# Edge stage without barriers, and a last layer begun inside the attention's last set: a four-layer graph network on one core

### Which function is being tuned?

```python
def _L1_gnn_ref(h, ...):                      # layer 1: edge network and a gated update
    m_in = jnp.concatenate([h[src], edge_attr], axis=1)
    m = jax.nn.relu(m_in @ W1.T + b1) @ W2.T + b2
    agg = jax.ops.segment_sum(m, dst, num_segments=h.shape[0])
    gi = agg @ W_ih.T + b_ih
    gh = h @ W_hh.T + b_hh
    ...                                       # r, z, n of a GRU, then h + bn(h_new)
def _L2_gnn_ref(x, ...):                      # layer 2: softmax over each node's edges, 8 heads
    ...
    out = jax.ops.segment_sum(alpha[:, :, None] * vs, src, num_segments=n)
def _L3_gnn_ref(x, wc, wn, bias, edge_index): # layer 3
    alpha = x @ wc
    beta = x @ wn
    sums = jax.ops.segment_sum(beta[dst], src, num_segments=x.shape[0])
    counts = ...                              # edges of each node
    return alpha + sums / counts[:, None] + bias
x = _layernorm(x + _L0_gnn_ref(x, edge_index, L0_gnn_weight, L0_gnn_bias))
x = _layernorm(x + _L1_gnn_ref(x, edge_index, edge_attr_128, ...))
x = _layernorm(x + _L2_gnn_ref(x, batch0, edge_index, L2_gnn_W))
x = _layernorm(x + _L3_gnn_ref(x, L3_gnn_wc, L3_gnn_wn, L3_gnn_bias, edge_index))
```

### What was edited?

At the start of the edges, the attribute loads of the first 6 visits are issued right behind layer 0's products, ahead of the eight parameter vectors, which now follow one in each of the first eight turns of six visits. w2 is loaded before layer 0 ends, and ACT and DVE split it ahead of the edges, where POOL and DVE did so behind them. The row of in-degrees (nine small matmuls) is made within layer 0. At the end of the edges the barrier goes: a count that DVE raises takes its place, and PE turns only five of the eight blocks of sums before it begins with w2, the other three between the products. In the attention, POOL adds each finished set to the residual except those of the last head, whose two sets DVE adds. The barrier behind the attention goes; norm and turning of the first blocks begin while the last set's products are still to be made. The load of the turned counts waits for the last probabilities and no longer for that barrier. In the last layer, of DVE's three additions to a block two are done before the neighbour sums are there, one after.

```diff
                     sp.dma_start(ct_dram[i], ct_out[:, i % 4, :]).then_inc(s_ct[i % 4], 16)
+                if i == NB - 1:
+                    sp.wait_ge(s_cnt, 16)
+                    sp.dma_start(w2_s, w2_t.rearrange("(k p) n -> p k n", p=P)).then_inc(s_w2, 16)
...
-            sp.wait_ge(phase, 4)
-            for dest, vec in ((mean_s, run_mean), (var_s, run_var), (bn_a, gamma), (bn_b, beta), (brz_s, bih[0:2 * D]),
-                              (bhh_rz, bhh[0:2 * D]), (bin_s, bih[2 * D:3 * D]), (bhn_s, bhh[2 * D:3 * D])):
-                if dest is mean_s:
+            sp.wait_ge(l0_mm, NB)
+            for u in range(SLOTS):
+                attr_load(u, u)
+            late = ((mean_s, run_mean), (var_s, run_var), (bn_a, gamma), (bn_b, beta), (brz_s, bih[0:2 * D]),
+                    (bhh_rz, bhh[0:2 * D]), (bin_s, bih[2 * D:3 * D]), (bhn_s, bhh[2 * D:3 * D]))
+
+            def edge_round(r):
+                if not isinstance(r, int):
+                    for u in range(SLOTS):
+                        sp.wait_ge(attr_split, r * NV + u + 1)
+                        attr_load(u, u)
+
+                def loads(turn, last):
+                    if not last:
+                        for u in range(SLOTS):
+                            v = turn * SLOTS + u
+                            sp.wait_ge(attr_split, r * NV + v + (1 + SLOTS))
+                            sp.dma_start(attr_s[:, u, :], attr_t[:, bass.ds((v + SLOTS) * (SUPER * P), SUPER * P)])\
+                              .then_inc(s_attr[u], 16)
+                if isinstance(r, int):
+                    sp.wait_ge(phase, 4)
                     for u in range(4):
                         sp.wait_ge(s_ct[u], 32)
-                sp.dma_start(dest, vec.partition_broadcast(P)).then_inc(s_late, 16)
-            sp.dma_start(w2_s, w2_t.rearrange("(k p) n -> p k n", p=P)).then_inc(s_w2, 16)
...
+                    for turn, (dest, vec) in enumerate(late):
+                        loads(turn, False)
+                        sp.dma_start(dest, vec.partition_broadcast(P)).then_inc(s_late, 16)
+                    with sp.Fori(len(late), FULL - 1) as turn:
+                        loads(turn, False)
+                else:
+                    visits(sp, loads)
+                    sp.wait_ge(edge_tables_set, r * 2 + 2)
+                    sp.sem_inc(spacer, 1)
             rounds(sp, edge_round, 1, NB)
-            sp.wait_ge(phase, 8)
+            sp.wait_ge(edge_tables_set, 2)
...
-            sp.wait_ge(phase, 16)
+            sp.wait_ge(s_prob, H * NB)
             for i in range(NB):
-                sp.dma_start(ct[:, i, :], ct_dram[i]).then_inc(s_tback, 16)
+                sp.dma_start(ct[:, i, :], ct_dram[i]).then_inc(s_cback, 16)
...
             rounds(pool, gather_round, 1, NB)
-
-            pool.wait_ge(s_w2, 16)
-            for k in range(KD):
-                pool.tensor_copy(w2_hi[k][:], w2_s[:, k, :]).then_inc(w2_half, 1)
-            end_phase(pool, 3)
+            pool.wait_ge(edge_tables_set, 2)
...
+            def summed_sets(sets):
+
+                for n in sets:
+                    pool.wait_ge(s_att, n + 1)
+                    b, f = slice(n % 2 * 4, n % 2 * 4 + 4), slice(n // 2 * DH, (n // 2 + 1) * DH)
+                    done = half_done(pool.tensor_tensor(xn[:, b, f], xn[:, b, f], att[:, b, f], ALU.add))
+                return done
+            summed_sets(range(2 * H - 5))
             pool.wait_ge(s_wcn, 32)
             pool.wait_ge(s_mm, (H - 1) * NB)
             split(wn_s, wn_hi, wn_lo)
-            end_phase(pool, 5)
             split(wc_s, wc_hi, wc_lo)
+            sums_done.append(summed_sets(range(2 * H - 5, 2 * H - 2)))
...
             act.activation(w1e_hi[:], w1e_s, ACT.Copy).then_inc(w1e_half, 1)
+            act.wait_ge(s_w2, 16)
+            for k in (1, 2, 3, 0):
+                if k == 0:
+                    act.wait_ge(s_pw[3], 32)
+                act.activation(w2_hi[k][:], w2_s[:, k, :], ACT.Copy).then_inc(w2_half, 1)
...
-            end_phase(act, 3)
+            act.wait_ge(s_late, 8 * 16)
+            act.activation(var_s, var_s, ACT.Sqrt, bias=eps_s[:, 0:1]).then_inc(bn_std, 1)
             for b in range(NB):
                 turned(NB + b, agg_hi, b % 2)
-            act.wait_ge(s_late, 8 * 16)
...
                 act.wait_ge(s_qk[n], 64)
-            for u in range(U + 7):
+            for u in range(U + 2):
+                if u == U + 1:
+                    turned_out(U // 4 - 2)
+                    act.activation(root[:, 0:1], eps_s[:], ACT.Sqrt).then_inc(root_set, 1)
                 if 2 <= u < U + 2:
                     prob_out(u - 2)
                 if u < U:
                     exps(u)
                 if u >= 10 and u % 4 == 2:
                     turned_out((u - 10) // 4)
-            end_phase(act, 5)
...
+                    if n == NB - 1:
+                        pe.wait_ge(y_set, NB)
+                        pe.wait_ge(wide_set, 1)
+                        pe.matmul(ps[:, 0, 0:1], ones[:], wide_n[:], start=True, stop=True).then_inc(wide_mm, 1)
+                        for b in range(NB):
+                            mm = pe.matmul(ps[:, 2 + b // 4, (b % 4) * P:(b % 4 + 1) * P], indeg[:, b:b + 1].broadcast_to([P, P]),
+                                           ident[:], start=True, stop=True)
+                            if b % 4 == 3:
+                                mm.then_inc(row_mm, 1)
...
+            pe.wait_ge(row_out, 2)
+            pe.wait_ge(wide_done, 1)
...
             rounds(pe, edge_round, 1, NB)
-            end_phase(pe, 3)
-
-            for b in range(NB):
+            pe.wait_ge(edge_tables_set, 2)
+
+            def turn_agg(b):
                 if b >= 2:
...
+            for b in range(KD + 1):
+                turn_agg(b)
             pe.wait_ge(w2_split, KD)
             for g in range(2 * KD):
                 c, m = g // KD, g % KD
                 pe.wait_ge(agg_out_t, 4 * c + 4)
                 if g >= 4:
                     pe.wait_ge(mt_out, g - 3)
-                if g == 3:
-                    pe.wait_ge(wide_done, 1)
                 f, n = slice(m * P, (m + 1) * P), slice(c * 512, (c + 1) * 512)
                 for k in range(KD):
-                    mm = three_passes(pe, ps[:, 4 + g % 4, :], k, w2_hi[k][:, f], w2_lo[:, k, f], agg_hi[:, k, n],
+                    mm = three_passes(pe, ps[:, 2 + g % 4, :], k, w2_hi[k][:, f], w2_lo[:, k, f], agg_hi[:, k, n],
                                       agg_lo[:, k, n], start=(k == 0), stop=(k == KD - 1))
                 mm.then_inc(mt_mm, 1)
+                if g + KD + 1 < NB:
+                    turn_agg(g + KD + 1)
...
-            end_phase(pe, 5)
-
+                if u == U:
+                    turn_back(U // 4 - 2)
+
+            def turn_third(i):
+                pe.wait_ge(x_set, 2 * NB + i + 1)
+                if i >= 2:
+                    pe.wait_ge(x3_out, i - 1)
+                turn_block(3 * NB + i, xn, i % 2)
+
+            def neighbours(n):
...
+            pe.wait_ge(s_low, U)
+            turn_third(0)
+            weigh(U // 4 - 1, 1)
+            turn_third(1)
+            turn_back(U // 4 - 1)
             pe.wait_ge(w_split, 3 * KD)
-            for i in range(NB + 2):
-                if i < NB:
-                    pe.wait_ge(x_set, 2 * NB + i + 1)
-                    if i >= 2:
-                        pe.wait_ge(x3_out, i - 1)
-                    turn_block(3 * NB + i, xn, i % 2)
-                if i >= 2:
-                    n = i - 2
-                    pe.wait_ge(x3_out, n + 1)
-                    if n >= 2:
-                        pe.wait_ge(bet_split, n - 1)
-                    s = slice(n * P, (n + 1) * P)
-                    for k in range(KD):
-                        mm = three_passes(pe, ps[:, 2 + n % 2, :], k, x3_hi[:, k, s], x3_lo[:, k, s], wn_hi[k][:], wn_lo[:, k, :],
-                                          start=(k == 0), stop=(k == KD - 1))
-                    mm.then_inc(bet_mm, 1)
+            neighbours(0)
+            for i in range(2, NB):
+                turn_third(i)
+                neighbours(i - 1)
+            neighbours(NB - 1)
...
+            for n, k in enumerate((1, 2, 3, 0)):
+                dve.wait_ge(w2_half, n + 1)
+                dve.tensor_tensor(w2_lo[:, k, :], w2_s[:, k, :], w2_hi[k][:].bitcast(F32), ALU.subtract).then_inc(w2_split, 1)
+            dve.wait_ge(w2_split, KD)
...
+                    if closes:
+                        dve.sem_inc(edge_tables_set, 1)
...
-                final = dve.value_load(win_i[0:1, NV - 1:NV], min_val=0, max_val=WINS - 1)
-                flush(NV - 1, final + 1)
                 dve.wait_ge(edge_hot, r * NV + NV)
                 dve.sem_inc(spacer, 1)
                 dve.tensor_scalar(rel[:], rel[:], open_s[:, 1:2], None, ALU.add).then_inc(edge_tables_set, 1)
-                dve.wait_ge(edge_tables_set, r + 1)
```

(180 more changed lines are left out.)

23 lines of the change are left out of this document (6 added, 17 removed).

### What does the profiler show before the change?

How to read it: one execution, slowest core, us unless ns; L and a number is a source line. 1 busy time by engine, 2 the same in 40 slices (tenths; PEclk the granted TensorE clock), 3 DMA queues, 4 the chain that set the end, 5 groups by cost and what they waited for, 6 DMA issues and landing times.

```text
span 1066.4 us, 17500 instructions
## 1 busy us (share of the span) xinstructions
PE 964.7 (90%) x4706; PEld 729.4 (68%) x4707; DVE 784.6 (74%) x1441; ACT 612.2 (57%) x964; POOL 395.7 (37%) x397
## 2 busy tenths in 40 slices
PE   6676995599999999999799999999989999995997
PEld 2343773487777777777586788888867777774885
DVE  4785953499988998998753777683278888897565
ACT  2366531599888889898524033243477777772410
POOL 1343103577777777777432312142000000033160
PEclk9776998799999999999969999999999999997999
DMA  7002415888888888888342000029573222204001
GB/s 276 1 2 112 178 70 192 278 254 261 260 261 263 255 264 262 257 260 257 113 178 99 1 1 1 1 99 341 172 187 71 61 60 61 60 2 158 1 30 49
DMA packets 62578, 152.11 MB, mean 143 GB/s; under 512 B 8240, under 2 KB 25392, under 8 KB 62256
## 3 DMA queue, kind: packets, MB, share of 16 engines
q1 hardware_dynamic: 41392, 82.08, 23.9%
q0 software_dynamic: 21120, 69.22, 21.1%
HBM read 130.30 MB, written 20.97 MB: 142 GB/s over the span
## 4 chain that ended last, share of the span: by engine, by line
PE 61%; POOL 14%; DVE 8%; issue 8%; ACT 4%; DMA 3%; SPq 1%; DVEq 0%; ACTq 0%; POOLq 0%
POOL arena L518 14%; PE ps L327 7%; PE ps L329 7%; PE ps L328 7%; PE ps L1074 6%; PE ps L1086 6%; PE ps L1107 5%; PE ps L1095 5%; PE ps L929 4%; PE ps L832 3%; PE ps L944 3%; DVE arena L1314 2%; DMA arena<-in_attr_t_dram 2%; PE ps L1172 1%; PE ps L1165 1%
## 5 line engine op out<-in xcount | busy, mean ns | idle before, releaser
L518 POOL DMA_INDIRECT arena<-messages_dram,src_i x264 | 254.0, 962 | 147.4 <-issue 135.8
L1440 DVE SCALAR_TENSOR_TENSOR msg_lo<-ps,msg_hi 128x1024 fp32r<-128x1024 f32 x132 | 161.5, 1223 | 9.1 <-ACT msg_hi L684 2.7
L675 ACT ACTIVATE ps<-arena 128x1024 f32<-128x1024 f32 x132 | 135.7, 1028 | 30.8 <-DMA arena<-messages_dram,src_i 17.3
L684 ACT ACTIVATE msg_hi<-ps 128x1024 fp32r<-128x1024 f32 x132 | 134.0, 1015 | 2.5 <-PE ps L929 2.4
L929 PE MATMUL ps<-w1e_hi,attr_hi 128*128 128x512 f32 x264 | 108.6, 411 | 28.3 <-ACT ps L675 26.3
L944 PE MATMUL ps<-msg_hi,oh_edge 128*128 128x512 f32 x264 | 104.6, 396 | 3.2 <-DVE msg_lo L1440 2.0
L929 PE MATMUL ps<-w1e_lo,attr_hi 128*128 128x512 f32 x264 | 103.8, 393 | 0.0
L929 PE MATMUL ps<-w1e_hi,attr_lo 128*128 128x512 f32 x264 | 103.8, 393 | 0.0
L944 PE MATMUL ps<-msg_lo,oh_edge 128*128 128x512 f32 x264 | 103.0, 390 | 0.0
L1561 DVE CUSTOM_DVE_ANT_0 arena<-ps,arena 128x1024 f32<-128x1024 f32 x64 | 78.2, 1222 | 25.5 <-PE ps L1086 19.0
L775 ACT ACTIVATE arena<-ps 128x512 f32<-128x512 f32 x128 | 69.6, 598 | 46.3 <-PE ps L1095 46.2
(11 more groups left out here) (296 smaller groups left out, 2032.4 us busy)
## 6 DMA issues: line engine op xcount, KB each, us to landing
arena<-in_attr_t_dram SPq DMA_DIRECT2D x132, 128.0 KB, 3.9
queries_keys_dram<-stage SPq DMA_DIRECT2D x16, 512.0 KB, 4.9
k_h<-queries_keys_dram SPq DMA_DIRECT2D x16, 512.0 KB, 6.8
arena<-messages_dram,src_i POOLq DMA_INDIRECT x264, 4.1
counts_dram<-arena SPq DMA_DIRECT2D x1, 4096.0 KB, 11.1
turned_counts_dram<-arena SPq DMA_DIRECT2D x8, 512.0 KB, 2.6
arena<-counts_dram SPq DMA_DIRECT2D x1, 4096.0 KB, 15.2
q_h<-queries_keys_dram SPq DMA_DIRECT2D x16, 256.0 KB, 5.2
```

Of the source, the lines that this page charges most:

```text
L518: pool.indirect_dma_start(out=gath[:, u, j * D:(j + 1) * D], out_offset=None, in_=p_dram, in_offset=bass.IndirectOffsetOnAxis(ap=src_i[:, ...
L675: act.activation(pair(u), gath[:, u % SLOTS, :], ACT.Copy).then_inc(seeded, 1)
L684: act.activation(msg_hi[:, u % PAIRS, :], pair(u), ACT.Relu).then_inc(hi_set, 1)
L1440: dve.scalar_tensor_tensor(msg_lo[:, u % PAIRS, :], pair(u), 0.0, msg_hi[:, u % PAIRS, :].bitcast(F32), ALU.max, ALU.subtract).then_inc(lo ...
```

### What were the times without the change?

| what | before |
|---|---|
| time, median of 3 runs | 1064.22 us (1063.69 to 1068.73) |
| the profiled execution | 1068.54 us, span 1066.4 us |
| PE busy | 964.7 us, 90% |
| DVE busy | 784.6 us, 74% |
| ACT busy | 612.2 us, 57% |
| POOL busy | 395.7 us, 37% |
| chain that ended last | PE 61%, POOL 14%, DVE 8%, issue 8%, ACT 4%, DMA 3% |

### What was predicted before the run?

The prediction took the edge stage as bound by POOL's gather issue and summed four places on the chain less a loss: 10 + 5 + 12 + 1.4 - 1 = 27.4 us, so 1064.2 becomes 1037 us, 1027 to 1047 in 8 cases of 10.

### Faster or slower?

Change in run time: -2.1%.

The changed kernel took 1043.51 us (median of 4 runs, 1041.54 to 1044.15) beside 1065.59 us before: ratio 0.9785, 95% interval 0.977 to 0.9799, so 22.9 us less by the ratio; the two medians are 22.1 us apart. The forecast was 1037 us.

The account below looks back on a forecast made before the run.

Parts of the forecast that it names:

- the start of the edges: Edge stage's front: attributes loaded early let the gather stream run through from the same start; 11 us less, 10 taken.
- the end of the edges: Behind the edges: in-degree row leaves PE's path, barrier shrinks, w2 starts after five turned blocks; 5 us in all.
- the last layer: From DVE's last probabilities to the first wn product: first block's work runs beside the last set; gain 12 us.
- the tail: End of the last layer: two additions of 0.70 us leave it; 1.4 us less.
- the attention's loss: In the attention: POOL's 14 sums and the wc split run beside a busy DVE; 1 us lost.
- the 11 us that were to stay: Before the first wn product: one summed set by POOL, one by DVE, one norm and turning remain; about 11 us.
- 23 us before the change: Old stretch from DVE's last probabilities at 959.36 to the first wn product at 982.50, taken as 23 us.
- The blocks behind that product: Last layer after the first wn product: the eight blocks follow at PE's pace as before.
- the pitch of the gathers: Edge stage: 264 gathers of 0.946 us, each with 0.30 us of issue, make a stream of about 329 us.
- the allowance of 1 us: Ahead of the edges: 10 of 11 us taken, as the w2 split and in-degree row now stand there.
- the prediction gave the barrier 1.5: Behind the edges: the barrier's 2.84 us was to shrink by some 1.5 us.
- the 32 us of its rival: In the attention: POOL slows DVE by 0.5 us in each of 64 units, giving 1069 us; slower given 0.02.

### Why the time fell by 22.9 us and not by 27.4

The main cause is the last layer begun inside the attention's last set. That part alone, put into the kernel before, gave 13.5 us by its ratio (1054.05 us beside 1066.98, 12.9 us between the medians), where the whole change gave 22.9. PE's first product with wn came 21.7 us behind DVE's last probabilities and now comes 11.1 us behind them.

The time was forecast to fall by 27.4 us. In the profiled pair the start of the edges gave 3.2 us (forecast 10), their end 7.5 (forecast 5), the last layer with its tail and the attention's loss 13.0 (forecast 12.4). The total came out as near as it did in part because the misses have different signs, which is luck.

- **The last layer, forecast 12 us plus 1.4 in the tail less 1 in the attention.** The mechanism was right: drain, barrier, sum and norm of the first block left PE's path, and the 11 us that were to stay behind the last probabilities measured 11.1. The gain there was 10.5 us and not 12, because the prediction counted 23 us before the change from 959.36 us, the end of an earlier instruction of that kind. In the kernel before, the last one and the first wn product are

```profile
960.51 1.23 DVE L1568 SCALAR_TENSOR_TENSOR arena<-arena 128x1024 f32<-128x1024 f32 x1 [1.16 <-ACT arena L767]
982.16 0.77 PE L327 MATMUL ps<-wn_hi,x_hi 128*128 128x512 f32 x1
```

which is 21.7 us. The blocks behind that product, forecast to run as before, gave 1.4 us more until the neighbour sums, as PE's granted clock there has a mean of 1.00 and had 0.93 before. That the two add up to the 12 is luck. The end gave 1.6 us, and 0.5 us was given back in the attention. The lines of DVE show the tail: before, three instructions stood between PE's last product and the statistics,

```profile
1059.40 0.75 DVE L1620 SCALAR_TENSOR_TENSOR arena<-ps,r_out,arena 128x512 f32<-128x512 f32 x1 [2.57 <-PE ps L1172]
1060.18 0.69 DVE L1622 TENSOR_TENSOR arena<-arena,b_s 128x512 f32<-128x512 f32 x1
1060.91 0.69 DVE L1623 TENSOR_TENSOR arena<-arena,ps 128x512 f32<-128x512 f32 x1
1061.63 0.69 DVE L1188 BATCH_NORM_STATS2 stats<-arena 128x6 f32<-128x512 f32 x1
```

and one after the change:

```profile
1037.04 0.75 DVE L1701 SCALAR_TENSOR_TENSOR arena<-ps,r_out,arena 128x512 f32<-128x512 f32 x1 [1.43 <-PE ps L1226]
1037.83 0.69 DVE L1242 BATCH_NORM_STATS2 stats<-arena 128x6 f32<-128x512 f32 x1
```

- **What in it works.** With only the sums moved to POOL, and the barrier kept, the kernel gained 3.0 us (1063.49 us beside 1066.62); with the overlap and the sums left to DVE it took 1044.77 us, within the noise of the full change. So the overlap carries the gain, together with what moved along with it. Two such things were not separated. PE turns two blocks and not three ahead of the first wn product. And POOL splits wc within the last head, where it did so from 969.56 to 978.3 us, beside the first norms: three of DVE's instructions on the chain took 1.13, 1.64 and 1.60 us there, and 0.68, 0.68 and 0.55 us once POOL was done. An estimate from these rows is that up to 2.5 of the 10.5 us are due to the earlier split.

The overlap also moves the load of ACT's square-root table off the first block's norm. Before, the chain ran through all of it between the statistics and the deviation; after the change it starts while the last set's products are still to come, and 0.96 us of it (at 952.96) are still on the chain, so the rows do not show that it is saved. The load in the kernel before is

```profile
971.74 1.28 ACT L574 ACT_TABLE_LOAD   x1 [3.31 <-DVE mv L1189]
```

The Trainium skill (ScalarE: Activation LUTs, What ACT_TABLE_LOAD costs) gives about 1283 ns for one, and the traces agree with 1.28 us.

- **The start of the edges, forecast 10 us.** The mechanism was right, as the stream of gathers no longer stops for the first attributes, but two terms of the sum were mis-sized. First the pitch of the gathers: I took the median of 0.946 us and 0.30 of issue, 1.25 us, which gives 329 us. But 264 gathers last 264 times the mean, and the mean of one was 962 ns before and 965 ns after, as some take up to 1.19 us. The stream was 333.9 us. With only the attribute loads put ahead it was 333.1 us, where it had been 340.5, and the kernel was 7.6 us faster. Second the allowance of 1 us for what now stands ahead of the edges: the in-degree row on PE delays layer 0's last message, which was evicted at 173.5 instead of 171.2. DVE's wait for PE ahead of that message grew from 2.03 to 4.09 us, so the row is 2.06 us of the 2.3. With the row put back behind the edges, message and gather came at 171.6 and 176.3 instead of 173.5 and 178.8. The first gather started 5.3 us behind the message and not 4.6, but in two other kernels with the row in layer 0 it was 4.7, so this 0.7 us is not the row's and can be chance. In the profiled pair the start gave 6.6 - 3.0 - 0.4 = 3.2 us to the copy of the last window.

- **The end of the edges, forecast 5 us.** The profiled pair has 7.5 us. Some 1.5 of these are chance, since three other kernels with the old code there took 40.5 to 40.7 us and not 42.1, and one other kernel with the new code took 35.5 and not 34.6. So the gain is 5 to 6 us and the forecast sum held, but not its terms. Between the copy of the last window and the first turning, 5.0 us became 0.9: 4.1 us, where the prediction gave the barrier 1.5 by the 2.84 us of one line of the chain. From there to the first product with w2, 14.2 us became 7.7, as the row and three turned blocks left; of this 3.0 us came back behind it, where three turnings now stand between the products. With the barrier put back, the first turning came 5.6 us behind the window's copy, and w2's end 2.5 to 3.4 us later. The time of that kernel, 1045.38 us, is 0.5 us from the full change by the ratios and does not confirm even that size, so what the barrier alone costs stays open. With the row behind the edges the kernel took 1043.3 us, the same as the full change: what its move gave back here (2 to 3 us) it took at the front.

- **The feared slowing of the attention by POOL.** Of the 1 us that the prediction allowed, 0.5 us came in the profiled pair, and nothing like the 32 us of its rival. From w2's end to the last probabilities the time was 390.2 us before, 390.2 with POOL's sums alone, 390.2 with the overlap and the sums left to DVE, and 390.7 to 391.1 in the four kernels in which POOL both makes the sums and splits wc there. POOL was idle for over 10 us ahead of each of the sums before the splits.

### What carries over to other kernels?

A stage that issues one instruction after another hundreds of times is costed by the mean of its rows, first to last start, and not by the median: here the difference was 5 us of 334. A barrier is costed from the last useful instruction ahead of it to the first behind it, in both kernels (5.0 and 0.9 us here), and not by the one line of the chain that bears its name; what is left of this at the end of the stage can be less. Work moved ahead of the last result that a long stage waits for delays the whole stage, here by 2 us for nine small matmuls, and can cost there what it saves elsewhere. A stretch is counted between the starts of named instructions on the timeline, before and after, and not from where a piece of the chain ends.

### What did the runs show of the hardware?

DVE and POOL lengthen each other's instructions in some places. In the last head of the changed kernel POOL makes the low parts of wn and wc:

```profile
924.17 8.08 POOL L520 TENSOR_TENSOR wn_lo<-arena,wn_hi 128x512 fp32r<-128x512 f32 x4
...
934.45 8.02 POOL L520 TENSOR_TENSOR wc_lo<-arena,wc_hi 128x512 fp32r<-128x512 f32 x4
```

Each of these takes 2.0 us, where a subtraction of the same form took 1.29 us at 539.55 us (the low parts of whh), beside DVE instructions of which each takes one operand from PSUM. On DVE, one and the same instruction is short in one place and long in another:

```profile
936.63 1.22 DVE L1627 SCALAR_TENSOR_TENSOR arena<-arena 128x1024 f32<-128x1024 f32 x1
...
939.06 2.26 DVE L1627 SCALAR_TENSOR_TENSOR arena<-arena 128x1024 f32<-128x1024 f32 x1
```

The eight instructions of this line that start from 921.68 to 942.40 us took 1.49, 2.29, 1.21, 1.21, 1.55, 1.22, 2.26 and 1.21 us: four are untouched beside a busy POOL, and four wait for up to 1.07 us, which is not a general slowing. The Trainium skill (SBUF — State Buffer, SBUF: two separate sides) says that a DVE instruction with two SBUF inputs and a GpSimd instruction that reads SBUF exclude each other for a whole instruction, whichever starts first. The rows agree with that rule, as this DVE instruction reads two SBUF operands, but no run tests it alone. What it cost here is little: with the wc split in the last head and the sums left to DVE the attention took 390.2 us, as with the split behind it. Every kernel has the split of wn there, so the price of that one was not isolated.

PE's clock set part of the sum at the end of the edges. In the changed kernel the granted clock was 0.50, the lower of its two levels, from 530.0 to 533.5 us and 0.52 from there to 536.36, where the first products took 0.43 us each; from there on it was 1.00 and they took 0.23. PE had turned five blocks ahead of these products, with waits of 2.24 and 2.21 us before the first and after the second. With the row put back ahead of them, PE spent the slow time on the row instead: the granted clock was 0.50 from 528 to 532 us and 1.00 from 532.9 us, the third product. The same row took 1.89 us of the chain at full clock within layer 0 and 3.76 us at half clock behind the edges.
